# Four 128x128 comparisons in place of one 128x512 for the unweighted one-hots of a graph network

**Trace summary.** One profiled execution on the slowest core, in us unless ns is written; L12 is line 12 of the kernel. 1 busy time (PEld: TensorE's weight loads), 2 busy tenths in 40 slices (PEclk: granted clock), 3 DMA queues, 4 the chain that ended last, 5 costly groups with the idle time before them and its releaser, 6 DMA issues. The chain is left out here.

```text
span 13097.7 us, 176633 instructions
## 1 busy us (share of the span) xinstructions
PE 8251.2 (63%) x35232; PEld 5933.1 (45%) x35233; DVE 7276.9 (56%) x25858; ACT 2519.7 (19%) x9344; POOL 8233.6 (63%) x8440
## 2 busy tenths in 40 slices
PE   0210039377777777777775866669866656666666
PEld 0100039266666666666664642227633323332443
DVE  9700576277767767776776237770244444444444
ACT  0100002144434434433442220001000020002000
POOL 1777777777767767776773037770277617773776
PEclk9865555587767777777776899999855555555555
DMA  4010233222322232232222001120111241124112
GB/s 179 12 41 0 75 95 96 71 75 76 72 66 76 76 64 75 77 71 62 63 63 31 12 27 50 50 49 17 32 52 52 44 172 52 52 51 181 53 52 52
DMA packets 510099, 840.77 MB, mean 64 GB/s; under 512 B 201701, under 2 KB 336601, under 8 KB 484154
## 3 DMA queue, kind: packets, MB, share of 16 engines
q0 software_dynamic: 264704, 488.83, 15.4%
q1 hardware_dynamic: 237850, 335.57, 7.7%
q10 hardware_dynamic: 7200, 13.11, 0.3%
HBM read 555.82 MB, written 280.97 MB: 64 GB/s over the span
## 5 line engine op out<-in xcount | busy, mean ns | idle before, releaser
L983 POOL DMA_INDIRECT msg<-table,idx_now x6656 | 6572.9, 988 | 3782.9 <-ACT idx_now L996 1930.0
L1006 PE MATMUL ps<-oh,msg 128*128 128x128 f32 (+1 forms) x13312 | 4342.7, 437 | 2769.4 <-DMA msg<-table,idx_now 2323.7
L1006 PEld LDWEIGHTS ps<-oh,msg 128*128 128x128 f32 x13312 | 2748.8, 263 | 4427.2 <-DMA msg<-table,idx_now 3380.1
L1038 DVE TENSOR_TENSOR big<-ps,big 128x128 f32 (+1 forms) x6656 | 2116.7, 318 | 2824.4 <-PE ps L1006 1698.1
L996 ACT ACTIVATE idx_now<-idx 128x8 int32 (+1 forms) x840 | 174.6, 208 | 5007.0 <-PE ps L1006 4764.8
L1026 DVE TENSOR_SCALAR oh<-iota,node,w 128x128 f32<-128x128 f32 (+1 forms) x3344 | 1042.4, 391 | 49.5 <-issue 44.6
L694 POOL DMA_INDIRECT edge_list<-word_now,addr_now x784 | 810.2, 1033 | 273.7 <-issue 234.5
L917 POOL DMA_INDIRECT attr_rows<-big,addr_now x784 | 795.4, 1015 | 293.8 <-issue 235.4
L1020 DVE TENSOR_TENSOR oh<-iota,node 128x512 f32<-128x512 f32 x836 | 573.3, 686 | 360.0 <-PE ps L1006 262.6
L379 PE MATMUL ps<-rel_th,rel_oh 128*128 128x19 bf16 x832 | 57.8, 184 | 1055.8 <-DVE rel_th L420 1047.7
L1150 ACT ACTIVATE sorted<-ps 128x259 f32<-128x259 f32 x832 | 322.3, 387 | 1949.9 <-PE ps L1196 1656.3
(11 more groups left out here) (294 smaller groups left out, 14109.1 us busy)
## 6 DMA issues: line engine op xcount, KB each, us to landing
msg<-table,idx_now POOLq DMA_INDIRECT x6656, 2.5
table<-z_rows SPq DMA_DIRECT2D x100, 1024.0 KB, 3.8
attr_rows<-big SPq DMA_DIRECT2D x52, 1032.0 KB, 26.7
ar<-attr_rows SPq DMA_DIRECT2D x832, 64.5 KB
big<-in_edge_attr SPq DMA_DIRECT2D x48, 1024.0 KB
table<-table_rows SPq DMA_DIRECT2D x150, 256.0 KB
table<-big ACTq DMA_DIRECT2D x50, 256.0 KB, 3.1
edge_list<-word_now,addr_now POOLq DMA_INDIRECT x784
```

What stands on the lines that cost most here:

```text
L983: g.indirect_dma_start(bufs["msg"][:, s, :], None, table, bass.IndirectOffsetOnAxis(ap=bufs["idx_now"][:, h, s % HALF:s % HALF + 1], axis=0))\
L1006: last = nc.tensor.matmul(sum_of(q, k, width), lhsT=bufs["msg"][:, q * G + k, :], rhs=bufs["oh"][:, (q % 2) * G + k, :], start=True, stop= ...
L1038: v.tensor_tensor(at, sum_of(q, k, width), at, ALU.add).then_inc(g_add.sem, 1)
```

**Timings so far.**

- median of 3 runs: 13101.9 us (13099.25 to 13104.2)
- profiled execution: its time, its span: 13099.45 us, 13097.7 us
- the four passes: about 2518 to 7030 us
- busy over the span: TensorE matmul, VectorE, GpSimd: 8251.2, 7276.9, 8233.6 us
- busy in 3680 to 4860 us (1180 us): TensorE matmul, VectorE, ScalarE, GpSimd: 927.09, 863.16, 466.25, 869.26 us
- granted TensorE clock, whole span; 3680 to 4860 us: 0.69; 0.74

**Reference program.**

```python
etypes = jnp.argmax(edge_feat, axis=1)
src, dst = (edge_index[0], edge_index[1])
h = node_feat
for _ in range(N_STEPS):                                  # N_STEPS = 4
    trans = jnp.einsum('nd,tod->tno', h, W_edge) + b_edge[:, None, :]
    msg = trans[etypes, src]                              # one row of 128 per edge
    a = jax.ops.segment_sum(msg, dst, num_segments=N)     # summed by destination
    h = _gru_cell(a, h, W_ih, W_hh, b_ih, b_hh)
```

**Patch.** The branch without a weight, which only these four passes use, makes each tile's one-hot with an instruction of its own. The tile's destinations come as a column of 128 scalars, one per partition, in place of an operand broadcast along the tile. Only the last of the four signals the semaphore.

```diff
             if weight is None:
-                v.tensor_tensor(bufs["oh"][:, (q % 2) * G:(q % 2 + 1) * G, :],
-                                iota[:, 0:width].unsqueeze(1).to_broadcast([P, G, width]),
-                                code[:, cut(g * G, G)].unsqueeze(2).to_broadcast([P, G, width]), ALU.is_equal)\
-                    .then_inc(g_oh.sem, 1)
+                for k in range(G):
+                    last = v.tensor_scalar(bufs["oh"][:, (q % 2) * G + k, :], iota[:, 0:width],
+                                           code[:, cut(g * G + k, 1)], None, ALU.is_equal)
+                last.then_inc(g_oh.sem, 1)
                 return
```

**After the run.** About level: a run takes 0.44% less time than it did.

The changed kernel takes 13046.08 us (median of 5 runs, 13041.8 to 13048.84); the kernel before, run beside it, 13101.9 us. The ratio is 0.9956, 95% interval 0.9941 to 0.997: about 56 us faster. The profiled execution took 13046.51 us, with a span of 13044.8 us.

The account below looks back on a forecast made before the run. GpSimd's gathers were taken to bound the four passes; VectorE gained about 355 us of work, mostly hidden in its waits, and +40 us let through gave 13140 us, range 13060 to 13290 us.

Parts of the forecast that it names:

- GpSimd's gathers set the pace: First four gather passes: GpSimd's gathers and the time between them fill 4093 of 4300 us; it waits for indices only 206.5 us.
- The gathers' gain from the shorter comparisons: Four passes: gathers take 1006 ns against 953 ns later; up to 176 us could come back, but the sum counted none.
- the strongest rival: Wide comparison stretches the four passes' gathers; 3328 x 53 ns returns, up to 176 us, ending near 12930 us; faster: chance 0.14.
- Four comparisons at 1.11 us, 0.42 us more a group: VectorE's one-hots: price read from the weighted passes, against 0.686 us before; about 355 us of extra work over 836 groups.
- About 40 us let through, in the lockstep of VectorE and TensorE and as later index copies: Of up to 125 us landing on the loop between VectorE and TensorE, about a third reaches the time: +40 us.

**Why the prediction was wrong.**

The forecast was 13140 us and slower by over 0.2%; measured were 13046.08 us, a ratio of 0.9956 (0.9941 to 0.997). **The main cause: VectorE's wide comparison, reading two SBUF tensors for 0.69 us, held up GpSimd's gathers, which set the pace of the four passes; four short tensor_scalars hold them less. The mean gather went from 1006 to 980 ns, 88 us over 3328 gathers, of which 40 us came back as time between GpSimd's gathers.**

- *GpSimd's gathers set the pace: right.* Of 88 us taken off them, 48 us arrived as shorter passes, and where GpSimd had no new waits all of it did: the first pass and its gathers both shrank by 22.4 us.
- *The gathers' gain from the shorter comparisons was left out of the sum: the step that failed.* The prediction saw 1006 ns here against 953 ns in the later passes and named up to 176 us as the strongest rival, but its sum put this term at nothing and was built on VectorE's busy time alone; being faster by over 0.2% got a chance of 0.14. The trace of before held the answer: a gather that began 0.04 us into a wide comparison took 1.46 us in place of 0.94 us (135 gathers that began with 600 to 690 ns of one left lost 514 ns on the mean), and one that began 0.03 us into an operation of the same size with a PSUM source took 0.94 us. The size was half of that bound, 26 ns a gather and not 53: with 980 ns the gathers of these passes still stand above the 952 ns of the weighted ones, since other VectorE operations hold them too (a scan of two SBUF tensors, 35 us over all gathers of the changed kernel).
- *Is it the split or the form?* Four comparisons that still read two SBUF tensors gave gathers of 1005 ns and a ratio of 1.0007 (0.9998 to 1.0017); one wide comparison with one SBUF tensor and a pointer scalar (three of four one-hots then hold other values, with the same work) gave 983 ns and 0.9942 (0.9925 to 0.9958). So the form, not the split, is needed. What the form changes is how long GpSimd is held: the wide one with one tensor held gathers as well, but lasts 496 instead of 686 ns. Between four short ones with one tensor gathers got in (52 ns lost by a gather that began among them), between four with two tensors they did not (225 ns), though both rows last 0.9 us; why is not shown.
- *Four comparisons at 1.11 us, 0.42 us more a group: mis-sized.* They took 0.90 us, 0.21 us more. The price was read from comparisons with a second scalar and a multiplication.
- *About 40 us let through, in the lockstep of VectorE and TensorE and as later index copies: near in size and right in place, but from another cause, so the size was luck.* GpSimd did lose 40 us between its gathers, 38.5 us of them in waits for index copies. But they do not come from the comparisons' time: with VectorE's one-hots made as long (about 0.9 us a group) by a spare comparison, in a loop of 339 instructions a turn (eight steps), GpSimd had no new wait (ratio 0.9946). With the loop lengthened to 379 instructions instead, by waits on a semaphore that was long fulfilled, GpSimd waited mostly 2.3 to 2.6 us a turn in the second pass, and the ratio rose to 0.9973. With the changed kernel's loop lengthened in the same way, to 403, it was slower than before (1.0028, 1.0017 to 1.004). So the added instructions gave the time back, not the work, and repeated waits came only in passes in which code was loaded in every turn. Loading by itself is not enough: the instruction queue brought 292 packets in the kernel before and 397 in the changed one, but 397 as well with six such waits a one-hot added to the kernel before, and 494 with the spare comparison, both without repeated waits. The prediction counted instructions by their time and not by their number.

Left open: why one pass's loop is loaded anew in each turn and another's is not (331 instructions were, 338 were not); where the code lies was not varied by itself, and moves with every added instruction. Open too is how much of the waits is the loop's length and how much its loading, and why four two-tensor comparisons in a loop as long and as much loaded brought only 8.5 us of them, at 1005 ns a gather. A comparison with its row of numbers in PSUM was not tried on this kernel.

**What to carry to other kernels.**

Where GpSimd sets the pace, look in the timeline at which VectorE instructions lengthen its instructions before adding up VectorE's time; an engine that is not the bottleneck can slow the one that is. Prefer there a form that reads one SBUF tensor, and judge it by how long it holds the other engine, not by its own cost. An unrolled loop can pay for its number of instructions too: compare the packets of the instruction queue and the halts at the head of a turn before and after.

**What the runs showed of the hardware.**

- A gather that began with 600 to 690 ns of a two-SBUF comparison left took 514 ns more, with 300 to 450 ns left 277 ns more, and with under 150 ns left 7 ns more. A comparison that began inside a gather cost that gather 8 ns. The hold the other way was short: comparisons that began within 41 ns of a gather took up to 765 ns in place of 683.
- A 32-bit comparison with a pointer scalar took 281 ns for 128 elements and 480 ns for 512 (medians), (480 - 281) / 384 = 0.52 ns an element more; with two tensors 282 and 683 ns, 1.04 ns an element more. The Trainium skill, "VectorE: DVE Perf Modes", section "Mode 2×_2P — use both read ports for one tensor", says that a tensor_scalar on 32-bit SBUF data uses both read ports for twice the rate and a tensor_tensor cannot; both rates agree with that.
- Six waits on a semaphore that was long fulfilled, put ahead of every wide comparison, made the kernel faster, 0.9966 (0.9954 to 0.9979): 486 in place of 540 gathers began inside a comparison and lost 101.8 in place of 146.5 us.
- Loops of 316 to 403 VectorE instructions a turn brought about five packets of 8192 bytes in every turn of some passes, and loops of 308 to 373 none in others, with halts of 2.2 to 4.9 us where they did. The Trainium skill, "Runtime: NRT & Kernel Launch", section "Instruction fetch mechanics", says that a taken branch whose target is no longer held must wait for a load; the packets and halts once a turn agree with it.
